# Two store buffers for the weight split, values ahead of the pieces on TensorE, table reads and gate picks moved: a Perceiver layer on one core

## The chip, the cores and the metric

The kernel runs on one core of a Trainium2 chip. The metric is the device time of one execution in microseconds (us). Engines are named as in the profile: PE is TensorE's matmul side and PEld its weight loads, DVE is VectorE, ACT is ScalarE, POOL is GpSimd, SP is SyncE, which here only issues DMAs.

## The reference, cut to what matters

128 batches of 32 tokens with 256 features pass through three residual layers: a cross attention over 257 context rows with 16 heads and a relative bias, a cumulative attention pooling, and a mixture of 8 experts of which each token takes two.

```python
x = x + xattn(layernorm(x), ctx, wq, wk, wv, wo, rel_bias)      # softmax(q k + bias) v, then wo
x = x + pool(layernorm(x), Wk, bk, Wka, bka, Wv, bv, gamma, beta)
#   w = exp(key_att / 16); cumsum over tokens of (w / cumsum(w)) * keys, times values
x = x + moe(layernorm(x), gate_w, w1, w2, w3)
#   logits -> top 2 of 8 experts, sparse-mixer gates; out = sum gate * (silu(x w1) * (x w3)) w2
```

## The kernel before, in words

All matrix products that need it are made exact to about float32 by splitting both factors into a high and a low part (names `_hi`, `_lo`) and summing three products (helper `exact3`, line 97).

**Attention stage.** One loop over steps `n`, 160 of them; the first 128 carry one batch each. The order of work on each engine is written out by hand, and semaphores join the engines. In step `n`:

- PE: `scores(n)` (L556), `weigh(n-1)` (probabilities times values, L581), `keys_of(n+1)` (the product pk), then `pieces(n)`, then `values_of(n+1)` (the product pv), then `turn(n)` (transposes of the probabilities, L570). `scores(n+1)` waits in `wait_pieces_read(n)` until what the pieces left in PSUM has been read.
- ACT: `high_ctx(n+2)` (L791), the exponentials (L806), `high_k(n+1)` (L796), the reads of the pieces, `high_unit` (L894), `keep_v(n+1)` (L801), `keep_prT(n)` (L812), which `weigh(n)` waits for.
- DVE: `biased(n)` (bias and minimum, L988), `own_heads(n-1)`, the statistics, scans and routing of the pieces, `low_k(n+1)` (L966), and the other half of the transposed probabilities (L1002).
- POOL: `low_ctx(n+2)` (L408), `masked_q(n+1)` (L418 to L425), `low_unit` (L476), then the pieces' own work (inverse roots, `join_last`, `scale_attention`, products, scatters).
- SP: loads of context, stores and loads of units and statistics.

**Pieces** are the work of other layers for a group of 16 batches (four tiles of 128 tokens): projection of queries, output projection, pooling, logits and ranks. Each is given to a step by its constant `K_...` or `Q_...`, so they come back every 16 steps; a step is called by its place in this cycle, `n % 16`.

**Units.** The experts' weights are split once, in the shade of the attention loop: 96 units of 128 x 512. `units_at(n)` gives a unit to three steps in four. For one unit SP loads `unit_raw` (two buffers), ACT writes the high part (`high_unit`, step n), POOL the low part (`low_unit`, step n+1), and SP stores both (`store_unit`, step n+1) and loads the unit after next. `unit[0]` and `unit[1]` are one buffer each, so `high_unit(w)` waits in ACT's queue until unit w-1 has been stored.

**Expert stage.** 71 tiles of 128 rows, sorted by expert. PE takes for tile t: `up(t,0)`, `down(t-1,1)`, `turn_x(t+1)`, `turn_h(t,0)`, `up(t,1)`, `down(t,0)`, `turn_h(t,1)`. DVE multiplies, splits and adds (`gated`, `keep_y`, `keep_xT`, `keep_hT`) and finds gate and owner of each row (`pick_gate`, L1567 to L1571). POOL gathers the rows of the output (L1369), issues two conditional loads of the next expert's weights (`load_next`, L1358), whose source, target and condition it reads from tables into registers, and scatters the sums back (L1374). A gather waits for the scatter before it.

Of the kernel before, what the change touches and what calls it, by code (L numbers as in the profile page):

```python
# [17 lines left out]
F32 = mybir.dt.float32  # L18
# [7 lines left out]
P = 128  # L26
B, T, D = 128, 32, 256
S = 257
# [125 lines left out]
def attention_programs(nc, d, m, ctx, sems):  # L154


    if True:
# [3 lines left out]
        def sb(name, shape, dt=F32):  # L161
            return ctx.enter_context(nc.sbuf_tensor(name, shape, dt))
# [3 lines left out]

        prT = sb("prT", [P, SC, GROUPS, P])
        v = sb("v_all", [P, 2, SC, D])
        sc = sb("scores_biased", [P, 2, GROUPS, S])
        wk, wv, wq = split("wk", [P, CH, D]), split("wv", [P, CH, D]), split("wq", [P, CH, D])  # L170
        negbias = sb("negbias_all", [P, GROUPS, S])
        raw = sb("ctxT_all", [P, RING, CH, SK])
# [10 lines left out]
        rsum = sb("rsum", [P, 2, GROUPS])  # L183
        heads = sb("weighed_by_head", [P, CH, HPG, T])
        unit_raw = sb("unit_raw", [P, 2, 512])
        unit = split("unit", [P, 512])
        qxT = split("qxT", [P, CH, GTOK])

        m["x"] = sb("x_all", [P, TILES, D])
# [111 lines left out]
        def sync(sp):  # L301
# [49 lines left out]
            def store_unit(w):  # L351
                sp.wait_ge(s_ulo, w + 1)
                at = 512 * (w % 12)
                for part in range(2):
                    row = PARTS * (w // 12) + PARTS // 2 * part + at // PCOLS
                    sp.dma_start(d["wsplit"][row, :, at % PCOLS:at % PCOLS + 512], unit[part][:].bitcast(F32)).then_inc(s_ust, 16)

            def store_x2(c):
                sp.wait_ge(s_x2, pairs(c + 1))
# [43 lines left out]
        def gpsimd(pool):  # L403
# [69 lines left out]

            def low_unit(w):
                pool.wait_ge(s_uhi, w + 1)
                pool.tensor_tensor(unit[1][:], unit_raw[:, w % 2], unit[0][:].bitcast(F32), ALU.subtract).then_inc(s_ulo, 1)  # L476

            def scatter(c, i):
                pool.wait_ge(s_slot, c + 1)
# [13 lines left out]
            for n in range(STEPS):  # L493
                if 0 < n <= B:
                    keep_last(n - 1)
                if n + 2 < B:
                    low_ctx(n + 2)
                if n + 1 < B:
                    masked_q(n + 1)
                for w in units_at(n - 1):  # L500
                    low_unit(w)
                if n == 0:
                    q_root(1)
                for q in q_due(n, Q_STATS, 1):
                    q_root(q)
                for c in due(n, K_ROOT1):
                    scale_offset(c, 0)
                for c in due(n, K_ROOT2):
                    scale_offset(c, 1)
                for c in due(n, K_LAST):  # L510
                    join_last(c)
                for c in due(n, K_SCALE):
                    scale_attention(c)
                for c in due(n, K_EXK):
                    exp_keys(c)
                for c in due(n, K_R):
                    apply_values(c)
                for i in range(GT):
                    for c in due(n, K_SCATTER + i):
                        if i < SIZES[c]:  # L520
                            scatter(c, i)
                if n == B + K_SCALE:
                    pool.wait_ge(s_attn, B)
                    pool.wait_ge(s_rinv, B)
                    pool.wait_ge(s_ust, 2 * 16 * UNITS)
                    load_whole(pool, d, m, 0)

        def tensor(pe):
# [240 lines left out]
            for n in range(STEPS):  # L769
                if n < B:  # L770
                    if n:
                        wait_pieces_read(n - 1)
                    scores(n)
                if 0 < n <= B:
                    weigh(n - 1)
                if n + 1 < B:
                    keys_of(n + 1)
                if n == K_STAT + END[0]:
                    pe.wait_ge(s_pool, 80)
                    pe.wait_ge(m["s_wo"], 16 * HPG * GROUPS)  # L780
                pieces(n)
                if n + 1 < B:
                    values_of(n + 1)
                if n < B:
                    turn(n)

        def scalar(act):
# [15 lines left out]
            def exps(n):  # L803
                for g in range(GROUPS):
                    act.wait_ge(s_biased, GROUPS * n + g + 1)
                    act.activation(pr[:, n % 2, g, :], sc[:, n % 2, g, :], ACT.Exp, bias=nmax[:, n % 2, g:g + 1],  # L806
                                   scale=-1.0, accum_out=rsum[:, n % 2, g:g + 1]).then_inc(s_exp, 1)

            def keep_prT(n):
# [80 lines left out]

            def high_unit(w):
                act.wait_ge(s_uraw[w % 2], 16 * (w // 2 + 1))
                after(act, s_ust, 2 * 16 * w)
                act.copy(unit[0][:], unit_raw[:, w % 2]).then_inc(s_uhi, 1)  # L894

            act.wait_ge(s_small, 64)
            act.copy(wq[0][:], wq_raw).then_inc(s_wqh, 1)
# [13 lines left out]
            for n in range(STEPS):  # L911
# [13 lines left out]
                if n == 8:  # L925
                    act.wait_ge(s_pool, 80)
                    act.mul(bka16[:], vecs[:, 4, :], float(D) ** -0.5).then_inc(s_bka, 1)
                    act.wait_ge(s_bka, 1)
                for c in due(n, K_STAT):
                    keep_stats(c, banks(c, n))  # L930
                for c in due(n, K_Z):
# [21 lines left out]
                    route_exp(c)  # L953
                for w in units_at(n):
                    high_unit(w)
                if n + 1 < B:
                    keep_v(n + 1)
                if n < B:
                    keep_prT(n)

        def vector(dve):
# [21 lines left out]
            def biased(n):  # L983
                for g in range(GROUPS):
                    dve.wait_ge(s_scmm, GROUPS * n + g + 1)
                    after(dve, s_exp, GROUPS * (n - 2) + g + 1)
                    alone(dve, m)
                    dve.tensor_tensor_reduce(out=sc[:, n % 2, g, :], in0=psc[g][:, 0:S], in1=negbias[:, g, :],  # L988
                                             scale=1.0, scalar=3.0e38, op0=ALU.add, op1=ALU.min,
                                             accum_out=nmax[:, n % 2, g:g + 1]).then_inc(s_biased, 1)  # L990

# [269 lines left out]
def expert_programs(nc, d, m, ctx, sems):  # L1261


    if True:
# [74 lines left out]
        def gpsimd(pool):  # L1339
            pool.wait_ge(m["s_xout"], 16 * NG)  # L1340
            pool.wait_ge(m["s_wload"], 16 * PARTS)
            pool.wait_ge(s_xl[0], 16)
            pool.wait_ge(s_xl[1], 16)
            load_whole(pool, d, m, 1)
            pool.wait_ge(s_tabled, 3)
            pool.wait_ge(s_plain, 1)

            def table(name, t, top):
                return pool.value_load(m[name][0:1, bass.ds(t, 1)], min_val=0, max_val=top)  # L1349

            def load_next(t):
                pool.wait_ge(s_w2, NFH * t + 1)
                pool.wait_ge(m["s_wload"], 2 * 16 * PARTS + 32 * t)
                alone(pool, m)
                for n in ("part", "whole"):
                    count = 1 if n == "part" else PARTS
                    src, to = table(n + "_src", t, PARTS * E - count), table(n + "_dst", t, 2 * PARTS - count)
                    pool.dma_start(m["wbuf"][:, bass.ds(to, count), :], d["wsplit"][bass.ds(src, count)].rearrange("j p n -> p j n"),  # L1358
                                   cond=table(n + "_some", t, 1), bounds_check="skip_entire_dma").then_inc(m["s_wload"], 16)

            def pair(J):
                for u in range(2):
                    t = 2 * J + u
                    if not is_tile(t):
                        continue
                    pool.wait_ge(s_own, t + 1)
                    after(pool, s_added, 16 * t)
                    alone(pool, m)
                    pool.indirect_dma_start(ysb[:, u, :], None, d["out"], bass.IndirectOffsetOnAxis(owner[:, u, :], 0),  # L1369
                                            bounds_check=TOKENS - 1, oob_is_err=False).then_inc(s_base, 16)  # L1370
                    load_next(t)
                    pool.wait_ge(s_yk, t + 1)
                    alone(pool, m)
                    pool.indirect_dma_start(d["out"], bass.IndirectOffsetOnAxis(owner[:, u, :], 0), ysb[:, u, :], None,  # L1374
                                            bounds_check=TOKENS - 1, oob_is_err=False).then_inc(s_added, 16)
            peeled(pool, PAIRS, pair, 1, 2)
            pool.wait_ge(s_added, 16 * ETILES)
            pool.wait_ge(m["s_wload"], 2 * 16 * PARTS + 32 * ETILES)  # L1378
# [117 lines left out]
        def vector(dve):  # L1496
# [102 lines left out]
            def pair(J):  # L1599
                for u in range(2):  # L1600
# [5 lines left out]
                        keep_y(J - 1 if u == 0 else J, t - 1, (u + 1) % 2)  # L1606
                    if is_tile(t + 1):
                        keep_xT(t + 1, (u + 1) % 2)
                    keep_hT(t, 0)
                    gated(t, 1)  # L1610
                    keep_hT(t, 1)
                    if is_tile(t + 1):
                        pick_gate(J + u, t + 1, (u + 1) % 2)
            peeled(dve, PAIRS, pair, 1, 2)
            keep_y(PAIRS - 1, ETILES - 1, U_LAST)

# [3 lines left out]
def build(nc, d):  # L1620
# [4 lines left out]
    with ExitStack() as ctx:  # L1625
# [3 lines left out]
        def sem(name):  # L1629
# [16 lines left out]
            "s_on": sem("constants_loaded"),  # L1646
            "s_ctx": [sem(f"ctx_loaded{r}") for r in range(RING)],
            "s_wload": sem("expert_weights_loaded"),
            "s_ust": sem("unit_stored"),
            "s_pad": sem("pad_row_ready"),  # L1650
            "s_xout": sem("x2_stored"),
            "s_scat": sem("rows_scattered"),
# [87 lines left out]
```

## Time and profile before

| what | us |
|---|---|
| median of 3 runs (1992.34 to 2002.42) | 1992.64 |
| the profiled execution | 1993.17 |
| its span, first to last instruction | 1991.5 |
| PE busy, share of the span | 1721.4, 86% |
| POOL, DVE, ACT busy, share of the span | 973.5, 1086.2, 895.4; 49%, 55%, 45% |

The span lies 1.7 us inside the profiled execution's own time. A line number is that of the kernel before. A bracket such as `[1.72 <-ACT prT L812]` says how long the engine was idle ahead of the instruction and what ended that. Matmuls are pipelined, so a busy PE is not one at its peak; a granted clock (PEclk) of 1.00 is 2.4 GHz, of 0.5 would be 1.2 GHz throughout.

### The profile page before, as it was taken

The page shows a single profiled execution, that of the slowest core. Times are in us where ns is not written, and L with a number is a line of the kernel's source. Part 1 is how long each engine was busy: PE and PEld are TensorE (multiplying, and loading weights), DVE is VectorE, ACT ScalarE, POOL GpSimd, SP SyncE. Part 2 cuts the span into 40 slices and gives each one's busy share as a digit, 9 for nine tenths or more (in the row PEclk, how much of TensorE's full clock was granted, in tenths as well). Part 3 has the DMA queues.
Part 4 walks back from the last instruction along what each step waited for, and adds up shares of the span by engine and source line. Part 5 has one row for each costly group of instructions (what it writes and reads, how often), then busy time and mean ns, then how long its engine had stood idle before and what let it go on. Part 6 is the DMA issues. An engine that isn't in the chain of part 4 may idle for free. (4 is left out here: it accounts for less than half of the span.)

```text
span 1991.5 us, 44543 instructions
## 1 busy us (share of the span) xinstructions
PE 1721.4 (86%) x12685; PEld 1504.0 (76%) x12686; DVE 1086.2 (55%) x3093; ACT 895.4 (45%) x2199; POOL 973.5 (49%) x1570
## 2 busy tenths in 40 slices
PE   5788888988988978978888885599999999999997
PEld 4687777767777767768767764488888888888887
DVE  4455575775775775775765676534333333343443
ACT  3565656655655656556655642122222222222222
POOL 3466657577576577586586574222222222222222
PEclk8888998988988999989988987699999999999999
DMA  5434334334335235234334224513232433324110
GB/s 160 133 108 127 112 91 125 95 117 125 95 114 135 85 113 143 86 117 132 91 113 129 97 96 176 184 44 134 75 127 70 164 104 102 132 74 159 37 43 13
DMA packets 129250, 217.93 MB, mean 109 GB/s; under 512 B 19352, under 2 KB 82382, under 8 KB 125008
## 3 DMA queue, kind: packets, MB, share of 16 engines
q1 hardware_dynamic: 114032, 139.77, 24.1%
q0 software_dynamic: 14496, 75.81, 10.6%
q8 instruction: 74, 1.21, 0.3%
q10 hardware_dynamic: 576, 0.54, 0.1%
q14 instruction: 72, 0.59, 0.1%
HBM read 664.24 MB, written 74.28 MB: 371 GB/s over the span
## 5 line engine op out<-in xcount | busy, mean ns | idle before, releaser
L97 PE MATMUL p<-wbuf,xT_hi 128*128 x1136 | 368.5, 406 | 1.0 <-DVE xT_lo L1576 1.0
L408 POOL TENSOR_TENSOR ctxT_lo<-ctxT_all,ctxT_hi 128x512 fp32r<-128x512 f32 x128 | 165.4, 1292 | 364.6 <-ACT ctxT_hi L791 364.4
L581 PE MATMUL ppt<-prT,v_all 128*64 128x128 f32 x2048 | 165.5, 312 | 140.8 <-ACT prT L812 140.8
L806 ACT ACTIVATE pr<-scores_biased,nmax 128x257 f32<-128x257 f32 x512 | 254.7, 502 | 51.9 <-DVE nmax L988 51.9
L581 PEld LDWEIGHTS ppt<-prT,v_all 128*64 128x64 f32 x2048 | 129.9, 156 | 163.1 <-ACT prT L812 154.2
L97 PEld LDWEIGHTS p<-wbuf,xT_hi 128*128 128x128 f32 x1136 | 205.5, 190 | 39.6 <-issue 1.4
L97 PE MATMUL p<-wbuf,xT_lo 128*128 x568 | 224.0, 394 | 0.0
L97 PE MATMUL py<-wbuf,hT_hi 128*128 x1136 | 212.4, 285 | 12.4 <-DVE hT_lo L1580 11.7
L97 PEld LDWEIGHTS py<-wbuf,hT_hi 128*128 128x128 f32 x1136 | 184.4, 191 | 31.3 <-issue 22.0
L988 DVE CUSTOM_DVE_ANT_0 scores_biased<-psc,negbias_all 128x257 f32<-128x257 f32 x512 | 188.1, 422 | 34.7 <-PE psc L556 14.5
L1479 ACT CAST hT_hi<-phT 128x512 fp32r<-128x512 f32 x142 | 83.4, 587 | 235.0 <-PE phT L1408 229.7
L1580 DVE TENSOR_TENSOR hT_lo<-phT,hT_hi 128x512 fp32r<-128x512 f32 x142 | 97.7, 688 | 144.4 <-ACT hT_hi L1479 144.2
L97 PE MATMUL pk<-ctxT_hi,wk_hi 128*128 128x256 f32 x512 | 173.7, 339 | 0.0
L1369 POOL DMA_INDIRECT ysb<-out_x,owner x71 | 72.9, 1026 | 204.1 <-DMA out_x<-ysb,owner 96.3
L97 PE MATMUL pv<-wv_hi,ctxT_hi 128*128 128x256 f32 x512 | 163.2, 319 | 5.9 <-DVE nmax L988 5.9
L1593 DVE TENSOR_TENSOR h<-g,p 128x512 f32<-128x512 f32 x142 | 97.5, 687 | 128.8 <-PE p L97 112.8
L894 ACT CAST unit_hi<-unit_raw 128x512 fp32r<-128x512 f32 x96 | 59.3, 618 | 235.0 <-DMA split_weights<-unit_lo 222.9
L97 PE MATMUL py<-wbuf,hT_lo 128*128 x568 | 161.0, 284 | 0.0
L1002 DVE COPY prT<-ppt 128x512 f32<-128x512 f32 x128 | 87.6, 684 | 131.2 <-PE ppt L570 130.7
L97 PE MATMUL pk<-ctxT_lo,wk_hi 128*128 128x256 f32 x512 | 158.0, 309 | 0.0
L97 PE MATMUL pk<-ctxT_hi,wk_lo 128*128 128x256 f32 x512 | 157.3, 307 | 0.0
L1358 POOL DMA_DIRECT2D wbuf<-split_weights x142 | 18.8, 132 | 276.4 <-issue 276.4
(244 smaller groups left out, 4409.5 us busy)
## 6 DMA issues: line engine op xcount, KB each, us to landing
wbuf<-split_weights POOLq DMA_DIRECT2D x71, 6144.0 KB
wbuf<-split_weights POOLq DMA_DIRECT2D x79, 1536.0 KB
ctxT_all<-in_ctxT SPq DMA_DIRECT2D x128, 256.0 KB, 2.8
unit_raw<-in_w SPq DMA_DIRECT2D x96, 256.0 KB, 3.1
split_weights<-unit_hi SPq DMA_DIRECT2D x96, 256.0 KB
split_weights<-unit_lo SPq DMA_DIRECT2D x96, 256.0 KB
xt<-xs_scratch SPq DMA_DIRECT2D x71, 132.5 KB, 2.2
stat_spread<-stat_scratch SPq DMA_DIRECT2D x56, 128.0 KB, 4.8
```

The costliest lines, as they stand in the source:

```text
L97: mm = pe.matmul(out, stationary[a], moving[b], start=(first and i == 0), stop=(last and i == len(EXACT) - 1))
L408: pool.tensor_tensor(ctxT[1][:, n % 2], raw[:, n % RING], ctxT[0][:, n % 2].bitcast(F32), ALU.subtract).then_inc(s_cl, 1)
L581: mm = pe.matmul(ppv[GD * side:GD * (side + 1), P * pair:P * (pair + 1)], v[:, n % 2, c, GD * g:GD * (g + 1)], prT[:, c, g, :], start=(c = ...
L806: act.activation(pr[:, n % 2, g, :], sc[:, n % 2, g, :], ACT.Exp, bias=nmax[:, n % 2, g:g + 1], scale=-1.0, accum_out=rsum[:, n % 2, g:g + ...
L894: act.copy(unit[0][:], unit_raw[:, w % 2]).then_inc(s_uhi, 1)
L988: dve.tensor_tensor_reduce(out=sc[:, n % 2, g, :], in0=psc[g][:, 0:S], in1=negbias[:, g, :], scale=1.0, scalar=3.0e38, op0=ALU.add, op1=AL ...
L1002: dve.tensor_copy(prT[:, 1, :, :].rearrange("p g q -> p (g q)"), ppt[1][:]).then_inc(s_ptk[1], 1)
L1358: pool.dma_start(m["wbuf"][:, bass.ds(to, count), :], d["wsplit"][bass.ds(src, count)].rearrange("j p n -> p j n"), cond=table(n + "_some" ...
L1369: pool.indirect_dma_start(ysb[:, u, :], None, d["out"], bass.IndirectOffsetOnAxis(owner[:, u, :], 0), bounds_check=TOKENS - 1, oob_is_err= ...
L1479: act.copy(hT[0][:, hf, :], phT[hf][:]).then_inc(s_hTh, 1)
L1580: dve.tensor_tensor(hT[1][:, hf, :], phT[hf][:], hT[0][:, hf, :].bitcast(F32), ALU.subtract).then_inc(s_hTk, 1)
L1593: dve.tensor_tensor(h[:, hf, :], g[:, hf, :], p3[hf][:], ALU.mult).then_inc(s_gated, 1)
```

## The change

Five edits, with the same instructions on every engine but for semaphores:

1. `scores_biased` loses its second buffer, and `biased(n)` then waits for the exponentials of step n-1; the room goes to a second buffer of `unit_hi` and of `unit_lo`, with a store semaphore for each. `high_unit(w)` now waits for the store of unit w-2.
2. PE: `values_of(n+1)` goes ahead of `pieces(n)`.
3. ACT: `keep_v(n+1)` goes ahead of the reads of the pieces and of `high_unit`.
4. POOL, expert stage: the six table reads of `load_next(t)` go ahead of the wait for the tile's owner, and so of the gather.
5. DVE, expert stage: `pick_gate(t)` goes from the end of tile t-1 to tile t, behind `keep_xT(t+1)`.

```diff
-        sc = sb("scores_biased", [P, 2, GROUPS, S])
+        sc = sb("scores_biased", [P, GROUPS, S])
-        unit = split("unit", [P, 512])
+        unit = split("unit", [P, 2, 512])
...
-  sp.dma_start(d["wsplit"][row, ...], unit[part][:].bitcast(F32)).then_inc(s_ust, 16)
+  sp.dma_start(d["wsplit"][row, ...], unit[part][:, w % 2].bitcast(F32)).then_inc(s_ust[w % 2], 16)
...
             pieces of PE, step n:
-                pieces(n)
                 if n + 1 < B:
                     values_of(n + 1)
+                pieces(n)
                 if n < B:
                     turn(n)
...
             def high_unit(w):
                 act.wait_ge(s_uraw[w % 2], 16 * (w // 2 + 1))
-                after(act, s_ust, 2 * 16 * w)
-                act.copy(unit[0][:], unit_raw[:, w % 2]).then_inc(s_uhi, 1)
+                after(act, s_ust[w % 2], 2 * 16 * (w // 2))
+                act.copy(unit[0][:, w % 2], unit_raw[:, w % 2]).then_inc(s_uhi, 1)
...
             ACT, step n, behind high_k(n + 1):
+                if n + 1 < B:
+                    keep_v(n + 1)
                 for c in due(n, K_STAT):
                     keep_stats(c, banks(c, n))
...
                 for w in units_at(n):
                     high_unit(w)
-                if n + 1 < B:
-                    keep_v(n + 1)
                 if n < B:
                     keep_prT(n)
...
-                    after(dve, s_exp, GROUPS * (n - 2) + g + 1)
+                    after(dve, s_exp, GROUPS * (n - 1) + g + 1)
...
             POOL, expert stage, tile t:
+                    where = places(t)
                     pool.wait_ge(s_own, t + 1)
                     after(pool, s_added, 16 * t)
                     pool.indirect_dma_start(ysb[:, u, :], None, d["out"], ...).then_inc(s_base, 16)
-                    load_next(t)
+                    load_next(t, where)
...
             DVE, expert stage, tile t:
                         keep_xT(t + 1, (u + 1) % 2)
+                    if not (isinstance(J, int) and J == 0 and u == 0):
+                        pick_gate(J, t, u)
                     keep_hT(t, 0)
                     gated(t, 1)
                     keep_hT(t, 1)
-                    if is_tile(t + 1):
-                        pick_gate(J + u, t + 1, (u + 1) % 2)
```

## Rows read from the trace of the kernel before

**Rows 1.** Waits, whole span: engine, line, releaser, us in total, times, longest.

```profile
ACT unit_hi L894 <- DMA split_weights<-unit_lo: 222.9, 64, 7.4
...
PE ppt L581 <- ACT prT L812: 140.8, 62, 11.1
...
DVE weighed_gates L1567 <- DMA out_x<-ysb,owner: 49.9, 32, 2.7
```

**Rows 2.** Timeline around the end of step 86: start, us, engine, line, operation.

```profile
806.20 0.43 SPq L356 DMA_DIRECT2D split_weights<-unit_lo  x1
...
806.75 1.03 PE L570 MATMUL ppt<-consts,pr 128*128 128x128 f32 x8
...
808.78 0.62 ACT L894 CAST unit_hi<-unit_raw 128x512 fp32r<-128x512 f32 x1 [4.45 <-DMA split_weights<-unit_lo]
...
809.78 0.59 ACT L812 COPY prT<-ppt 128x512 f32<-128x512 f32 x1
...
810.42 1.09 PE L581 MATMUL ppt<-prT,v_all 128*64 128x128 f32 x16 [1.72 <-ACT prT L812]
```

**Rows 3.** Busy us by stretch: steps 3 to 15, steps 16 to 126.

```profile
64.28:169.48 105.20, 89.92 (x793) 81.90 (x792) 55.84 (x182) 61.23 (x169) 61.42 (x115) 0.87 0.35 105
169.48:1179.47 1009.99, 860.84 (x7349) 751.24 (x7349) 674.55 (x1980) 595.68 (x1575) 688.17 (x1087) 0.93 0.38 112
```

**Rows 4.** PE's waits, steps 16 to 126, and last row steps 3 to 15.

```profile
PE ppt L581 <- ACT prT L812: 113.1, 54, 5.9
...
PE ppt L581 <- ACT prT L812: 15.0, 6, 3.5
```

**Rows 5.** Busy us by step (PE, PEld, DVE, ACT, POOL; PEclk): steps 97, 98, 99, 110, 111.

```profile
905.40:911.22 5.82, 5.82 (x61) 5.35 (x60) 5.13 (x17) 4.78 (x14) 3.68 (x8) 1.00 0.82 229
911.22:917.93 6.71, 6.71 (x69) 6.24 (x68) 6.12 (x21) 4.58 (x13) 5.79 (x9) 1.00 1.05 229
917.93:929.88 11.95, 8.77 (x67) 7.79 (x66) 3.98 (x13) 7.12 (x18) 11.78 (x14) 0.86 0.43 138
...
1021.58:1030.02 8.44, 5.91 (x63) 5.40 (x62) 8.09 (x17) 3.51 (x11) 7.40 (x13) 1.00 0.41 121
1030.02:1039.58 9.56, 8.61 (x60) 7.90 (x60) 5.98 (x15) 4.67 (x13) 7.26 (x10) 0.64 0.25 79
```

**Rows 6.** Timeline of POOL in steps 98 and 99, first and last of 16.

```profile
912.13 1.28 POOL L408 TENSOR_TENSOR ctxT_lo<-ctxT_all,ctxT_hi 128x512 fp32r<-128x512 f32 x1 [2.14 <-ACT ctxT_hi L791]
...
925.44 0.74 POOL L425 TENSOR_TENSOR qbd_lo<-qbd_f,qbd_hi 128x256 fp32r<-128x256 f32 x1
```

**Rows 7.** Timeline of ACT at the end of step 97.

```profile
910.46 0.59 ACT L801 COPY v_all<-pv 128x512 f32<-128x512 f32 x1 [0.31 <-PE pv L97]
910.94 0.59 ACT L812 COPY prT<-ppt 128x512 f32<-128x512 f32 x1
```

**Rows 8.** PE's waits from 1370 us on, expert stage.

```profile
PE phT L1408 <- DVE h L1593: 10.3, 17, 0.9
PE py L97 <- DVE hT_lo L1580: 9.6, 14, 2.8
```

**Rows 9.** DMA issues of the page: KB each, median us from issue to landing.

```profile
unit_raw<-in_w SPq DMA_DIRECT2D x96, 256.0 KB, 3.1
```

**Rows 10.** Timeline of the expert stage: POOL over one tile, PE's turns of rows.

```profile
1604.58 1.03 POOL L1369 DMA_INDIRECT ysb<-out_x,owner  x1 [2.36 <-DVE owner L1569]
...
1606.41 0.38 PE L1389 MATMUL pxT<-consts,xt 128*128 128x128 f32 x2
...
1607.00 0.04 POOL L1358 DMA_DIRECT2D wbuf<-split_weights  x1 [1.39 <-issue]
...
1609.40 0.04 POOL L1358 DMA_DIRECT2D wbuf<-split_weights  x1 [2.36 <-issue]
...
1613.76 1.02 POOL L1369 DMA_INDIRECT ysb<-out_x,owner  x1 [2.37 <-DMA out_x<-ysb,owner]
...
1615.96 0.38 PE L1389 MATMUL pxT<-consts,xt 128*128 128x128 f32 x2
```

More of the change, by code:

```diff
@@ L355, in store_unit @@
                     row = PARTS * (w // 12) + PARTS // 2 * part + at // PCOLS
-                    sp.dma_start(d["wsplit"][row, :, at % PCOLS:at % PCOLS + 512], unit[part][:].bitcast(F32)).then_inc(s_ust, 16)
+                    sp.dma_start(d["wsplit"][row, :, at % PCOLS:at % PCOLS + 512], unit[part][:, w % 2].bitcast(F32)).then_inc(s_ust[w % 2], 16)
             def store_x2(c):
@@ L475, in low_unit @@
                 pool.wait_ge(s_uhi, w + 1)
-                pool.tensor_tensor(unit[1][:], unit_raw[:, w % 2], unit[0][:].bitcast(F32), ALU.subtract).then_inc(s_ulo, 1)
+                pool.tensor_tensor(unit[1][:, w % 2], unit_raw[:, w % 2], unit[0][:, w % 2].bitcast(F32), ALU.subtract).then_inc(s_ulo, 1)
             def scatter(c, i):
@@ L524, in gpsimd @@
                     pool.wait_ge(s_rinv, B)
-                    pool.wait_ge(s_ust, 2 * 16 * UNITS)
+                    for stored in s_ust:
+                        pool.wait_ge(stored, 16 * UNITS)
                     load_whole(pool, d, m, 0)
@@ L805, in exps @@
                     act.wait_ge(s_biased, GROUPS * n + g + 1)
-                    act.activation(pr[:, n % 2, g, :], sc[:, n % 2, g, :], ACT.Exp, bias=nmax[:, n % 2, g:g + 1],
+                    act.activation(pr[:, n % 2, g, :], sc[:, g, :], ACT.Exp, bias=nmax[:, n % 2, g:g + 1],
                                    scale=-1.0, accum_out=rsum[:, n % 2, g:g + 1]).then_inc(s_exp, 1)
@@ L985, in biased @@
                     dve.wait_ge(s_scmm, GROUPS * n + g + 1)
-                    after(dve, s_exp, GROUPS * (n - 2) + g + 1)
+                    after(dve, s_exp, GROUPS * (n - 1) + g + 1)
                     alone(dve, m)
-                    dve.tensor_tensor_reduce(out=sc[:, n % 2, g, :], in0=psc[g][:, 0:S], in1=negbias[:, g, :],
+                    dve.tensor_tensor_reduce(out=sc[:, g, :], in0=psc[g][:, 0:S], in1=negbias[:, g, :],
                                              scale=1.0, scalar=3.0e38, op0=ALU.add, op1=ALU.min,
@@ L1349, in table, with places, load_next @@
                 return pool.value_load(m[name][0:1, bass.ds(t, 1)], min_val=0, max_val=top)
-            def load_next(t):
+            def places(t):
+                return [(table(n + "_src", t, PARTS * E - count), table(n + "_dst", t, 2 * PARTS - count),
+                         table(n + "_some", t, 1), count) for n, count in (("part", 1), ("whole", PARTS))]
+            def load_next(t, where):
                 pool.wait_ge(s_w2, NFH * t + 1)
@@ L1354, in load_next @@
                 alone(pool, m)
-                for n in ("part", "whole"):
-                    count = 1 if n == "part" else PARTS
-                    src, to = table(n + "_src", t, PARTS * E - count), table(n + "_dst", t, 2 * PARTS - count)
+                for src, to, some, count in where:
                     pool.dma_start(m["wbuf"][:, bass.ds(to, count), :], d["wsplit"][bass.ds(src, count)].rearrange("j p n -> p j n"),
-                                   cond=table(n + "_some", t, 1), bounds_check="skip_entire_dma").then_inc(m["s_wload"], 16)
+                                   cond=some, bounds_check="skip_entire_dma").then_inc(m["s_wload"], 16)
             def pair(J):
@@ L1648, in build @@
             "s_wload": sem("expert_weights_loaded"),
-            "s_ust": sem("unit_stored"),
+            "s_ust": [sem("unit_stored0"), sem("unit_stored1")],
             "s_pad": sem("pad_row_ready"),
```

## The prediction, written before the changed kernel was run

> **What bounds the kernel now.** I read the waits of the whole span first [rows 1], then one place of the longest wait in order of time [rows 2], then stretches and single steps with busy times and clock [rows 3 to 5].
>
> The waits name a chain [rows 1]. ACT waits 222.9 us, at 64 of 96 units, for the store of the previous low part, and PE waits 140.8 us, 62 times, ahead of its product with the values, for ACT's copy of the transposed probabilities. [rows 2] show that these are one thing. The store of unit w-1 is issued at 806.20; `high_unit(w)` starts only at 808.78, 2.6 us later, after ACT has been idle for 4.45 us; behind it in ACT's queue stand `keep_v` and `keep_prT`, so the copy starts at 809.78 and PE's product at 810.42, having waited 1.72 us. The wait feeds itself: the late copy makes the next step's `high_ctx` late, that POOL's `low_ctx`, `masked_q` and `low_unit`, and that the next store. Only the step without a unit breaks the circle.
>
> An undisturbed step is PE's: step 97 takes 5.82 us with PE busy for 5.82 [rows 5]. Some steps of the cycle are slower for other reasons. In step 110 (place 14 of 16) DVE is busy 8.09 of 8.44 us, because `low_k`, for which the next scores wait, stands behind reciprocals and a scan. The PE idle there also costs clock: in step 111 the granted clock is 0.64 [rows 5], most of it at 1.2 GHz instead of 2.4.
>
> In the expert stage PE is nearly always busy; from 1370 us on it waits 10.3 + 9.6 us for DVE [rows 8].
>
> **The change, part by part.**
>
> *Second unit buffers.* `high_unit(w)` then waits for the store of w-2, issued about a step or more before; at 5.8 us a step [rows 5] and 2.6 us from issue to release [rows 2] it has landed. SP issues the load of the raw unit w+2 right behind the store of w, and it lands in 3.1 us [rows 9], also inside the step ahead of `high_unit(w+2)`. I take it as hidden, and keep the other end as a rival. What the stall is worth:
> - Steps 16 to 126: PE's waits for the copy are 113.1 us [rows 4].
> - The clock after them: mean 0.93 over 860.8 busy us [rows 3]. If a share x runs at half speed, 1 - x/2 = 0.93, x = 0.14, 120 us slow, 60 us to be had. Not all: place 15 is slow behind DVE's wait at place 14, which stays. There x = 2 x 0.36 = 0.72 of 8.61 us [rows 5], 6.2 us slow, 3.1 us lost; six such steps keep 19, and 41 come back.
> - Gross: 113 + 41 = 154 us. Steps 3 to 15: 15.0 us of waits [rows 4], and clock 0.87 over 89.9 busy us [rows 3], x = 0.26, 23 us slow, 12 back: 27 us.
>
> What is late next takes some of it (the 1010 us hold 111 steps, 6.9 cycles of 16):
> - POOL, places 2 and 3. It works from 912.13 to 926.18 (the end of the last row of [rows 6]), 14.05 us with hardly a gap, on step 98's `low_ctx`, `masked_q`, unit and `join_last`, and then on what the scores of step 100 wait for. Its first instruction can start about 1.8 us into step 98 (0.9 us in these rows; ACT's copy then ends some 0.85 us later by the reordering below). So the two steps take at least 15.9 us. They took 6.71 + 11.95 = 18.7, and PE alone would need 6.71 + 7.5 = 14.2 (8.77 busy at 0.86 [rows 5]: 2.5 slow, 1.2 back). 1.7 us a cycle stay.
> - ACT's tail, below: 0.6 us a cycle.
> So 2.3 x 6.9 = 16 us are taken back, and some 2 us of the early 27. Net: 154 - 16 = 138, and 25.
>
> *One scores buffer.* `biased(n)` needs the exponentials of step n-1, for which `turn(n-1)` has waited before `scores(n)` start. Nothing; were it not covered, the row of L988 would show ACT as its releaser.
>
> *Pieces behind values, `keep_v` ahead of the reads.* PE's sum is the same. What changes is the cover of the reads. A piece's result used to be read while PE did values and `turn`; now only `turn` (1.03 us [rows 2]) lies between the piece's end and the next scores. One read as long as the copy of [rows 7], 0.59, fits. Two in a row with a DVE subtraction behind each (the queries' split, place 2) would stick out by about 0.9 us, but POOL is later there anyway. Then the tail: a read 0.6 to 0.7, `high_unit` 0.62, `keep_prT` 0.59, about 1.9 us; `weigh` starts behind `turn` and the scores, 1.03 + 0.92 us (in [rows 2] `turn` ends at 807.78, and the scores where PE's wait of 1.72 begins, 808.70). So it just fits; 0.1 to 0.2 us at four places, 0.6 a cycle, is my value. In steps without a piece `high_unit` used to fill a gap of ACT's ahead of `keep_v`, which still waited 0.31 us for PE [rows 7]; now it stands behind, `keep_prT` moves back with it, and that is the 0.85 us above. Bounds: 0, and the whole tail uncovered (the third rival).
>
> *Expert stage.* `pick_gate` at the end of tile t-1 waited for the scatter before, 49.9 us in all [rows 1], with `gated` and so PE's transposes queued behind it. At its new place the scatter that it needs is a whole tile old; its three small instructions delay `keep_hT(t,0)` by some 0.5 us, which `up(t,1)` hides on PE (uncovered it would be 0.5 a tile). SP's next load of rows waits for it too, and has most of a tile left. POOL's circle is gather, two loads, scatter, gather: 1604.58 to 1613.76, 9.2 us, against 9.55 us from one turn of rows on PE to the next [rows 10]; a slower landing puts POOL past the tile. Ahead of the two loads lie 1.39 + 2.36 = 3.75 us of idle, with the table reads in it. Under the scatter's landing (2.37) they add at most 1.4 us ahead of the gather, and take more out behind it. I take the shorter circle: PE's 19.9 us [rows 8] go, with clock and start-up in the ratio above (41 to 113) 27; I take 25. Bounds: 27, and a loss, if the reads lengthen the circle, to 10 us in each of 71 tiles, 32 us.
>
> **Sum.** 138 + 25 + 25 = 188 us off the profiled execution's 1993.2, which stands 0.5 us over the median shown: 1805 us. Start and tail of the attention stage stay.
>
> **A rule against it.** All POOL work of the loop, 688 of 1010 us [rows 3], has to fit into about 872. In [rows 6] `low_ctx` takes 1.28 us while DVE works, so nothing there shows a block. The Trainium skill (SBUF — State Buffer, Who interferes with whom) says that a VectorE instruction with two SBUF inputs and a GpSimd instruction that reads SBUF shut each other out; by that rule denser steps would lengthen both, as in the first rival.
>
> **The rivals.**
> - *POOL or DVE becomes the bound in more places.* For: POOL's share rises from 68 to 79%, DVE's from 67 to 77% (674.6 of 872 [rows 3]), and POOL has 11.78 us of work in step 99, DVE 8.09 in step 110 [rows 5]. Against: most steps have under 7. If nine heavy places a cycle each stall 1 us more, 62 us come back: 1867.
> - *The unit's circle closes again through the raw load.* SP has one queue; if the load lands after ACT reaches `high_unit`, ACT waits under another name. Against: the raw buffer is double already, and 3.1 us is short. Half to nearly all of the loop's 163 us stay: 1885 to 1965.
> - *Slower: ACT's tail is uncovered in every step.* If reads, `high_unit` and `keep_prT` behind the late pieces found no cover, each step would carry 1.9 us more: 1.9 x 111 = 211 us against 188 gained, 2016. It decides from 188 / 111 = 1.7 us a step on. Against: `turn` and scores are 1.95 us of PE's own [rows 2].
>
> **How the numbers follow.** Forecast (1770 to 1850): 0.72. First rival (1850 to 1890): 0.12. Second (1885 to 1965): 0.08. Third: 0.04. Under 1770, if place 14 and its slow clock go too: 0.04. The range 1770 to 1870 takes the forecast and the nearer part of the first rival, about 0.8. Half a per cent, 10 us, is about what a measurement of this kernel can tell from no change: faster 0.94, same 0.02, slower 0.04.
>
> **What would show it.** ACT's wait at L894 for the store is gone or below 20 us; PE's wait at L581 for ACT is below 30 us; steps 96 to 111 take about 126 us (before, 893.6 to 1039.6, 146); place 14 still has PE waiting for `low_k`, place 3 for `masked_q`. In the expert stage the wait of L1567 is gone and PE's waits at L1408 and L97 are below 10 us. I am wrong if L894 waits for `unit_raw`, if L581's wait stays with a read of a piece ahead of it on ACT, or if L556 waits for reads of pieces at most places.

## The result, and the profile after

The changed kernel takes 1810.93 us (median of 3 runs, 1805.66 to 1811.99) against 1992.64 us (1992.34 to 2002.42) for the kernel before: a ratio of 0.9067, 95% interval 0.9017 to 0.9117, about 9.3% less time. The profiled execution spans 1810.3 us, before it was 1991.5. In the code after, the lines of the attention stage from PE's on are numbered one higher (POOL's, up to L483, keep their numbers) and those of the expert stage three to four higher: L581 is L582, L894 is L895, L1567 is L1571.

The page gives, for each engine, busy time, share of the span and instructions, and further down the granted clock of TensorE in 40 slices.

```profile
span 1810.3 us, 44576 instructions
...
PE 1657.8 (92%) x12685; PEld 1453.0 (80%) x12686; DVE 1081.1 (60%) x3093; ACT 901.4 (50%) x2199; POOL 969.8 (54%) x1570
...
PEclk8899999999999999999999876999999999999999
```

PE is busy for 92% of the span now, and its clock stays at nine tenths or more in every slice (45 us each) but the first two and a dip of three, from 996 to 1131 us, around the end of the attention stage; the expert stage begins at 1112.42. The waits of the whole span answer to [rows 1]. ACT's wait for the store has no row any more. All that is left of ACT's waiting at that line is

```profile
ACT unit_hi L895 <- DMA unit_raw<-in_w: 13.0, 3, 11.3
```

of which the 11.3 us lie at the start of the program. PE's waits, whole span:

```profile
PE psc L557 <- POOL qbd_lo L425: 31.6, 22, 3.7
...
PE ppt L582 <- ACT prT L813: 11.3, 1, 11.3
...
PE py L97 <- DVE hT_lo L1584: 5.3, 5, 1.8
```

The product with the values waits for ACT's copy of the probabilities once, 57 us after the start, instead of 62 times. What leads the list is another wait, ahead of the scores, for POOL's low part of the queries (`masked_q`). The timeline at the end of step 86 (queues of SP and ACT) answers to [rows 2]:

```profile
704.36 0.43 SPq L356 DMA_DIRECT2D split_weights<-unit_lo  x1
...
705.48 0.61 ACT L895 CAST unit_hi<-unit_raw 128x512 fp32r<-128x512 f32 x1
...
705.99 0.59 ACT L813 COPY prT<-ppt 128x512 f32<-128x512 f32 x1
```

`high_unit` begins 1.12 us after that store was issued, not 2.6, and without a wait: the store it needs is the one before that, issued at 696.79. Now the stretches of [rows 3], steps 3 to 15 and 16 to 126 (columns: length; busy time of PE, PEld, DVE, ACT, POOL; granted clock; DMA share; GB/s):

```profile
65.64:145.24 79.60, 79.04 (x793) 72.09 (x793) 54.49 (x182) 61.19 (x169) 61.02 (x114) 1.00 0.44 134
145.24:1024.81 879.57, 817.78 (x7349) 710.01 (x7349) 670.05 (x1980) 601.34 (x1575) 687.56 (x1089) 0.98 0.43 129
```

The first went from 105.20 to 79.60 us, the second from 1009.99 to 879.57. Where the 130.4 us of the second come from can be added up. The waits for the copy, 113.1 us [rows 4], are gone. PE is busy for 43.1 us less with the same 7349 products, since the clock is 0.98 instead of 0.93. Against these 156.2 us stand PE's new waits in this stretch:

```profile
PE psc L557 <- POOL qbd_lo L425: 29.6, 21, 3.7
PE psc L557 <- DVE kT L967: 21.7, 20, 3.8
PE psc L557 <- DVE qxT_lo L1041: 4.6, 6, 0.8
PE psc L557 <- ACT hT_all L857: 1.7, 6, 0.3
```

POOL's 29.6 us were 2.4 before, the reads of pieces (4.6 + 1.7) were nothing, and DVE's `low_k` fell from 30.1 to 21.7. That is 25.1 us given back net, and 156.2 - 25.1 = 131.1, the measured sum within 1 us. Single steps 97, 98, 99, 110 and 111, for [rows 5]:

```profile
779.92:785.76 5.84, 5.84 (x62) 5.37 (x62) 5.05 (x17) 4.03 (x13) 3.68 (x8) 1.00 0.77 203
785.76:793.31 7.55, 6.78 (x70) 6.23 (x69) 5.79 (x22) 6.49 (x18) 6.05 (x11) 1.00 0.94 257
793.31:801.34 8.03, 7.35 (x66) 6.50 (x67) 4.43 (x14) 7.09 (x19) 7.95 (x11) 1.00 0.35 112
...
881.46:891.12 9.66, 5.91 (x60) 5.39 (x61) 8.80 (x17) 5.65 (x15) 9.13 (x12) 0.98 0.30 98
891.12:899.68 8.56, 7.31 (x60) 6.70 (x61) 6.93 (x16) 4.76 (x13) 7.09 (x12) 0.82 0.49 156
```

Step 99 fell from 11.95 to 8.03 us. In this cycle step 98 rose from 6.71 to 7.55 and step 110 from 8.44 to 9.66. The rise of step 98 is there in every cycle: the seven steps of place 2 take 51.1 us where they took 46.1. That of step 110 is not: the seven steps of place 14 fell from 60.0 to 57.8 us. PE's wait for POOL lies elsewhere. Of the 21 waits, 7 with 9.5 us are in place 3 and 13 with 19.5 us in places 13 to 15; in the four cycles from step 32 on these three places wait 3.7 to 5.1 us a cycle for it, in the cycle shown only 0.6. POOL in steps 98 and 99, the same two instructions as in [rows 6]:

```profile
787.18 1.29 POOL L408 TENSOR_TENSOR ctxT_lo<-ctxT_all,ctxT_hi 128x512 fp32r<-128x512 f32 x1 [2.91 <-ACT ctxT_hi L792]
...
800.51 0.74 POOL L425 TENSOR_TENSOR qbd_lo<-qbd_f,qbd_hi 128x256 fp32r<-128x256 f32 x1
```

From 787.18 to 801.25 POOL needs 14.07 us, as before (14.05), and the next scores begin at 801.34, right behind it. ACT at the end of step 97, for [rows 7], in its new order:

```profile
784.99 0.59 ACT L802 COPY v_all<-pv 128x512 f32<-128x512 f32 x1 [0.83 <-PE pv L97]
785.47 0.62 ACT L895 CAST unit_hi<-unit_raw 128x512 fp32r<-128x512 f32 x1
785.99 0.59 ACT L813 COPY prT<-ppt 128x512 f32<-128x512 f32 x1
```

In the expert stage (from the first turn of rows to PE's end) 715.84 us became 689.02. From 1220 us on, PE's wait for DVE's `hT_lo` is 3.5 us, 4 times, where [rows 8] had 9.6 us in 14 waits and 10.3 us for `h`. POOL over one tile, for [rows 10]:

```profile
1441.15 1.02 POOL L1378 DMA_INDIRECT out_x<-ysb,owner  x1 [3.11 <-DVE ysb L1590]
1445.84 1.02 POOL L1373 DMA_INDIRECT ysb<-out_x,owner  x1 [3.67 <-issue]
1446.36 0.58 POOL L1361 DMA_DIRECT2D wbuf<-split_weights  x2
1450.29 1.01 POOL L1378 DMA_INDIRECT out_x<-ysb,owner  x1 [3.34 <-DVE ysb L1590]
1455.44 1.03 POOL L1373 DMA_INDIRECT ysb<-out_x,owner  x1 [4.15 <-issue]
```

The 1.39 + 2.36 us that stood ahead of the two loads are now ahead of the gather, 3.67 to 4.15 us of "issue", while the scatter lands, and POOL then waits over 3 us for DVE. So here it is no longer POOL's circle that paces the tile.

### The profile page after: what moved, and what is told of

Read it like the earlier page. It is cut to its first block, busy times and chain, and to the rows that moved or that the text cites. A ratio compares the mean times of both kernels' runs of the same rounds, so it can differ in the third digit from the quotient of the medians.

```text
span 1810.3 us, 44576 instructions
## 1 busy us (share of the span) xinstructions
PE 1657.8 (92%) x12685; PEld 1453.0 (80%) x12686; DVE 1081.1 (60%) x3093; ACT 901.4 (50%) x2199; POOL 969.8 (54%) x1570
## 4 chain that ended last, share of the span: by engine, by line
PE 44%; POOL 22%; issue 12%; DMA 5%; DVE 5%; SPq 1%; POOLq 0%; ACT 0%; DVEq 0%; ACTq 0%
PE p L97 18%; PE py L97 10%; POOL ctxT_lo L408 5%; POOL qbd_hi L418 3%; POOL qbd_f L418 3%; PE phT L1412 3%; POOL unit_lo L476 3%; POOL qbd_lo L425 2%; PE pk L97 2%; POOL xs_scratch L483 2%; DMA out_x<-ysb,owner 2%; PE pv L97 2%; DMA ysb<-out_x,owner 2%; PE ppt L582 2%; PE psc L557 2%
## 5 line engine op out<-in xcount | busy, mean ns | idle before, releaser
L1373 POOL DMA_INDIRECT ysb<-out_x,owner x71 | 72.8, 1026 | 294.6 <-issue 176.4
L989 DVE CUSTOM_DVE_ANT_0 scores_biased<-psc,negbias_all 128x257 f32<-128x257 f32 x512 | 188.2, 423 | 59.9 <-PE psc L557 41.1
L1378 POOL DMA_INDIRECT out_x<-ysb,owner x71 | 72.6, 1023 | 218.6 <-DVE ysb L1590 217.7
L557 PE MATMUL psc<-kT,qbd_hi 64*128 64x258 f32 x1024 | 115.6, 313 | 66.8 <-POOL qbd_lo L425 31.6
L582 PE MATMUL ppt<-prT,v_all 128*64 128x128 f32 x2048 | 150.4, 293 | 12.4 <-ACT prT L813 11.3
L97 PE MATMUL pk<-ctxT_hi,wk_hi 128*128 128x256 f32 x512 | 159.8, 312 | 0.0
L557 PEld LDWEIGHTS psc<-kT,qbd_hi 64*128 64x128 f32 x1024 | 84.4, 193 | 92.0 <-issue 34.7
L97 PE MATMUL pk<-ctxT_lo,wk_hi 128*128 128x256 f32 x512 | 145.4, 284 | 0.0
L97 PE MATMUL pk<-ctxT_hi,wk_lo 128*128 128x256 f32 x512 | 145.0, 283 | 0.0
L97 PE MATMUL pv<-wv_hi,ctxT_lo 128*128 128x256 f32 x512 | 144.2, 282 | 0.0
L97 PE MATMUL pv<-wv_lo,ctxT_hi 128*128 128x256 f32 x512 | 143.9, 281 | 0.0
```

Of the source, the lines that this page charges most:

```text
L97: mm = pe.matmul(out, stationary[a], moving[b], start=(first and i == 0), stop=(last and i == len(EXACT) - 1))
L557: mm = pe.matmul(psc[g][:, 0:SP2], qbd[a][r:r + GD, n % 2, g // 2, :, :].rearrange("p h t -> p (h t)"), kT[b][r:r + GD, n % 2, g // 2, :], ...
L582: mm = pe.matmul(ppv[GD * side:GD * (side + 1), P * pair:P * (pair + 1)], v[:, n % 2, c, GD * g:GD * (g + 1)], prT[:, c, g, :], start=(c = ...
L989: dve.tensor_tensor_reduce(out=sc[:, g, :], in0=psc[g][:, 0:S], in1=negbias[:, g, :], scale=1.0, scalar=3.0e38, op0=ALU.add, op1=ALU.min, ...
```

## The experiments

The theory after the result: the second unit buffers carry the whole gain of the attention loop, the earlier table reads the gain of the expert stage, and what is given back goes to POOL's `masked_q`. The rivals: the order of the pieces carries part of the loop's gain, or `pick_gate`'s place that of the expert stage. The lines shown are cut to the core of each edit.

**Only the buffers.** The kernel before, with the second unit buffers and the single scores buffer.

```
-                act.copy(unit[0][:], unit_raw[:, w % 2])
+                act.copy(unit[0][:, w % 2], unit_raw[:, w % 2])
-                after(act, s_ust, 2 * 16 * w)
+                after(act, s_ust[w % 2], 2 * 16 * (w // 2))
```

> The kernel before with the second unit buffers (and the single scores buffer) alone; old order on PE and ACT, old expert stage. Theory: the store wait carries the whole gain of the attention loop, so steps 16 to 126 take 870 to 885 us instead of 1010 and the whole about 1836 us (1993 less 130 less 25), with the expert stage as before; ACT's wait at L894 under 20 us. Rival (the order is needed with the buffers): half of it or less, 1900 us or more. Rival (the raw load closes the circle): L894 waits for unit_raw, over 1890 us.

Measured: 1818.14 us (1815.46 to 1826.81), ratio 0.9111, 0.9068 to 0.9155. The loop's stretch, step 98 of it, and PE's wait for POOL in the loop:

```profile
144.92:1005.08 860.16, 810.44 (x7349) 707.95 (x7349) 667.51 (x1980) 597.53 (x1574) 683.07 (x1087) 0.99 0.44 132
...
771.99:778.72 6.73, 6.73 (x71) 6.26 (x70) 6.08 (x21) 5.79 (x16) 5.80 (x9) 1.00 1.02 257
...
PE psc L557 <- POOL qbd_lo L425: 16.3, 12, 3.2
```

The buffers alone take the whole of the loop's gain, here even more than the full change (860.16 against 879.57 us) and more than the 870 to 885 us expected, so the whole is 18 us under the expected 1836. Step 98 keeps its 6.73 us, all PE, and POOL's wait is 16.3 instead of 29.6 us. ACT waits for the raw unit for 16.3 us in the whole span, 13.7 of them at the start: the raw load does not take the store's place. The expert stage stays at 715.31 us. This run has the single scores buffer too; DVE has no wait of L989 for ACT in it, nor in the full change.

**Only the order.** The kernel before, with pieces behind values and `keep_v` ahead of the reads.

```
-                pieces(n)
                 if n + 1 < B:
                     values_of(n + 1)
+                pieces(n)
```

> The kernel before with the order alone: values ahead of the pieces on PE, keep_v ahead of the reads and of high_unit on ACT; one unit buffer. Theory: the store wait goes on, but only keep_prT and no longer keep_v stands behind it, so each of about 55 waiting steps is some 0.5 us shorter: 27 us, about 1965 us, L894 still waiting over 180 us. Rival (the order carries the gain): 1860 us or less. Rival (uncovered reads cost): slower than 1993.

Measured: 1975.47 us, ratio 0.9900 (0.9862 to 0.9937). ACT's wait, and the end of one step:

```profile
ACT unit_hi L894 <- DMA split_weights<-unit_lo: 156.3, 59, 6.0
...
795.57 0.62 ACT L894 CAST unit_hi<-unit_raw 128x512 fp32r<-128x512 f32 x1 [3.23 <-DMA split_weights<-unit_lo]
...
796.09 0.58 ACT L812 COPY prT<-ppt 128x512 f32<-128x512 f32 x1
```

With `keep_v` ahead of the wait only the copy of the probabilities is left behind it. The wait falls from 222.9 to 156.3 us (over 180 was expected), and the loop gives 14 us (995.92). The order helps where the wait exists, and less than the 27 us expected. The 1% is not added to that of the buffers, which remove the wait itself.

**Only the expert stage, and its two parts.** First both parts:

> The kernel before with the two edits of the expert stage alone (table reads ahead, pick_gate moved). Theory: the attention stage as before, the expert stage 27 us shorter, about 1966 us; DVE's wait at L1567 gone. Rival (the expert stage gained only because the stage ahead left it in another state): under 10 us, over 1983.

Measured: 1974.62 us, 0.9889 (0.9852 to 0.9926); the stage takes 689.79 us, 26 less. Then the table reads alone:

```
+                    where = places(t)
                     pool.wait_ge(s_own, t + 1)
...
-                    load_next(t)
+                    load_next(t, where)
```

> The kernel before with the table reads of load_next ahead of the gather alone; pick_gate stays at the end of tile t-1. Theory A (pick_gate's wait for the scatter in DVE's queue was what held PE, the reads only shorten POOL's circle): POOL's circle is shorter, so the scatter ends sooner and most of the wait goes too: 15 to 27 us off, 1966 to 1978 us. Theory B (pick_gate's place is the cause and the reads are neutral or worse, since they stand ahead of the gather): within 8 us of before or slower.

And `pick_gate`'s new place alone:

```
+                    if not (isinstance(J, int) and J == 0 and u == 0):
+                        pick_gate(J, t, u)
                     keep_hT(t, 0)
...
-                    if is_tile(t + 1):
-                        pick_gate(J + u, t + 1, (u + 1) % 2)
```

> The kernel before with pick_gate moved alone; the table reads stay behind the gather. Theory (the table reads ahead of the gather shorten POOL's circle, and that alone gives the 27 us of the expert stage): POOL's circle stays long, the landing of the gather holds keep_y instead of pick_gate, and under 8 us come off. Rival (the move alone is as good, so that either edit is enough): 15 to 27 us.

Measured: the reads alone 1970.48 us, 0.9884 (0.9833 to 0.9936), stage 688.38, the whole gain of this part. With the reads alone `pick_gate`, at its old place, waits 6.5 us for the scatter instead of 49.9:

```profile
DVE weighed_gates L1570 <- DMA out_x<-ysb,owner: 6.5, 8, 1.4
```

`pick_gate` alone 2007.25 us (2001.64 to 2012.71), 1.0043 (1.0026 to 1.0060), stage 729.63 in its profiled execution, 13.8 us worse. The expectation of up to 8 us off missed: by itself the edit costs time. Two rows of that kernel's waits:

```profile
PE py L97 <- DVE hT_lo L1580: 36.8, 22, 4.3
...
DVE ysb L1586 <- DMA ysb<-out_x,owner: 113.6, 45, 6.4
```

DVE's wait for the scatter in `pick_gate`, 49.9 us [rows 1], is gone; its wait for the gather in `keep_y`, which also stands ahead of `keep_hT`, is 113.6 us where it was 100.6 before, and PE waits for `hT_lo` 36.8 us, where it was 11.7 in the whole stage before ([rows 8] had 9.6 from 1370 us on). PE's wait for `h` falls from 10.9 to 0.6 us, so PE waits 14.8 us more for DVE, about what the stage grew. So DVE waits less and PE more: the table reads are still in POOL's circle, and with them taken out POOL waits for DVE instead (225.6 us, 70 times, at the scatter in the run with the reads alone). Why DVE's `hT_lo` is later than before, rather than as late, is not settled.

**The old order with everything else.** If the order is worth nothing once the buffers are there, then the buffers with the new expert stage should be at least as fast as the full change.

```
+                pieces(n)
                 if n + 1 < B:
                     values_of(n + 1)
-                pieces(n)
```

> The changed kernel with the old order on PE and ACT (pieces ahead of values, keep_v behind the reads and high_unit): unit buffers and expert stage alone. Theory, from the runs of each part alone (loop 860 us against 880 in the changed kernel, expert stage 689 us): the order costs some 19 us, so about 1791 us (1785 to 1798). Rival (the order is as good as neutral, as forecast): 1805 us or more.

Measured: 1804.58 us (1795.26 to 1807.31), 0.9020 (0.8997 to 0.9042). The expected 1791 missed by 13 us: the order does not cost some 19 us, as that value took from profiles, and the time stands at the rival's 1805. The interval overlaps that of the full change. The loop's stretch and wait for POOL:

```profile
146.39:1020.72 874.33, 822.03 (x7349) 718.09 (x7349) 669.76 (x1980) 598.39 (x1574) 683.41 (x1087) 0.97 0.43 129
...
PE psc L557 <- POOL qbd_lo L425: 23.1, 14, 3.2
```

This loop is the same program as that of the run with the buffers alone, and its profiled execution took 14 us more, at 0.97 instead of 0.99 of the clock and with 7 us more wait for POOL. So the length of this loop varies by that much between two executions, and a difference of 5 or 10 us between two profiles of it proves nothing. What varies at its root stays open.

**The queries first on POOL.** If `masked_q` behind `low_ctx` is what costs, the two exchanged should take most of POOL's wait away.

```
-                if n + 2 < B:
-                    low_ctx(n + 2)
                 if n + 1 < B:
                     masked_q(n + 1)
+                if n + 2 < B:
+                    low_ctx(n + 2)
```

> The changed kernel with one swap on POOL: masked_q(n+1) ahead of low_ctx(n+2) in each step. Theory (PE waits for masked_q at places 2 to 3 and 11 to 0 because it stands behind low_ctx, which waits for ACT; it needs neither): PE's wait for qbd_lo, 29.6 us in the loop, falls under 8 us, and 15 to 25 us come off, 1786 to 1796 us. Rival (POOL's amount of work is the bound there, and its lateness goes on as lateness of low_ctx): within 6 us of 1811.

> Both: the old order on PE and ACT, and masked_q ahead of low_ctx on POOL; unit buffers and expert stage as changed. Theory: PE's wait for qbd_lo, 16.3 us in the loop with the old order, goes as well: about 1777 us (1770 to 1785), what is left being DVE's low_k (32 us). Rival: 1791 us as without the swap.

Measured: with the new order 1783.46 us (1782.14 to 1784.99), 0.8933 (0.8918 to 0.8947); with the old order 1776.25 us (1770.58 to 1778.42), 0.8892 (0.8872 to 0.8911). The loop takes 852.15 and 845.69 us. PE's waits in the loop, new order:

```profile
PE psc L557 <- DVE kT L967: 24.0, 19, 2.8
PE psc L557 <- POOL qbd_lo L425: 6.6, 4, 3.5
PE psc L557 <- DVE qxT_lo L1041: 4.6, 6, 0.8
```

POOL's wait falls from 29.6 to 6.6 us, which shows the cause; the median falls by 27 us. In the loop the 27.4 us less are 23.0 of this wait and 6.0 of PE's busy time (the clock is 0.99), less 2.3 that the wait for `low_k` grows. DVE's busy time falls too, from 670.05 to 647.20 us with the same 1980 instructions (its collisions with POOL are looked at in the next section), but PE's wait for DVE does not fall with it. The intervals of the two orders don't overlap: here, without that wait, the new order costs 7 us. 5 of them lie in place 2, whose seven steps sum to 51.1 us with it and 46.2 without, where the queries' reads show as the wait for `qxT_lo`.

**The unit first on ACT.** If the tail behind `keep_v` is what makes POOL's work late, `high_unit` ahead of `keep_v` should take that back.

```
+                for w in units_at(n):
+                    high_unit(w)
                 if n + 1 < B:
                     keep_v(n + 1)
...
-                for w in units_at(n):
-                    high_unit(w)
```

> The changed kernel with high_unit moved ahead of keep_v on ACT, into ACT's gap while PE does values; the pieces stay behind the values. Theory (the order costs because high_unit stands behind keep_v, so that keep_prT, high_ctx and with it POOL start 0.6 to 0.85 us later): PE's wait for qbd_lo falls from 29.6 to about 16 us and 10 to 14 us come off, 1797 to 1801 us; the query split's reads at place 2 still stick out. Rival (the late reads of the pieces are what costs): within 4 us of 1811.

Measured: 1804.22 us (1801.92 to 1807.08), 0.9035 (0.9019 to 0.9050), not told apart from the full change; the 10 to 14 us expected did not come. The waits show why:

```profile
PE psc L557 <- DVE kT L967: 35.3, 24, 3.8
PE psc L557 <- POOL qbd_lo L425: 8.9, 6, 3.2
```

POOL's wait falls by 20.7 us, and about 11 of them come back as the wait for `low_k` (the row counts one wait at the loop's end that the 21.7 us of the full change leave out; counted alike, it is 32.8). Place 14 sums to 61.53 instead of 57.81 us over seven steps, and the loop is 8 us shorter, 871.37.

**Without `pick_gate`, and with DVE lightened at place 14.** Both start from the old order with the queries first. One puts `pick_gate` back where it was. The other moves the first half of a scan (`pool_keys`) behind `low_k` on DVE:

```
+                for c in due(n, K_KW + 1):
+                    pool_keys(c, 1)
...
                     low_k(n + 1)
...
+                for c in due(n, K_KW):
+                    pool_keys(c, 0)
```

> Unit buffers, table reads ahead of the gather, masked_q ahead of low_ctx; old order on PE and ACT, and pick_gate at its old place. Theory (pick_gate's move is neutral once the table reads are ahead): as with it, 1776 us within 5. Rival: 8 us or more slower.

> Unit buffers, expert stage as changed, old order on PE and ACT, masked_q ahead of low_ctx, and on DVE the first half of pool_keys (place 14) moved behind low_k. Theory (place 14 is slow because low_k stands behind 4 us of other work, and the clock of place 15 goes with it): place 14 falls from 8.2 to 8.8 us to under 7, and 6 to 12 us come off 1776. Rival (DVE's amount of work from place 13 to 15 is the bound): place 15 grows by what place 14 loses, within 4 us of 1776.

Measured: without `pick_gate` 1774.93 us (1769.06 to 1777.69), 0.8887 (0.8866 to 0.8908): with the reads ahead its place makes no difference. With the scan later 1772.83 us (1772.09 to 1777.93), 0.8884 (0.8866 to 0.8903): not told apart from the version that it starts from. Steps 110 and 111 of that version, then of the one with the scan later:

```profile
855.25:863.45 8.20, 5.91 (x61) 5.39 (x61) 7.86 (x17) 5.62 (x15) 7.73 (x12) 1.00 0.46 144
863.45:871.11 7.66, 7.43 (x61) 6.71 (x61) 6.48 (x16) 4.26 (x13) 5.77 (x11) 0.78 0.53 175
```

```profile
854.38:860.38 6.00, 5.92 (x63) 5.39 (x62) 5.69 (x15) 4.96 (x14) 5.83 (x11) 1.00 0.30 92
860.38:869.02 8.64, 5.97 (x60) 5.41 (x61) 8.54 (x18) 5.45 (x15) 8.34 (x11) 1.00 0.51 160
```

Place 14 becomes PE's own 6.00 us and DVE's burden turns up one step later (8.54 of 8.64 us). Place 14 falls from 57.5 to 41.4 us over seven steps; place 15 rises from 44.3 to 50.7 over six, and place 3 to 60.69 over seven (54.75 before). Most of the 16 us are gone again, and the times don't tell the two kernels apart.

The three versions with the old order and the queries first are the fastest: about 11% under the kernel before and 2% under the full change.

## Why the prediction was right, and where its terms were off

*The circle through the store.* Right, and shown: the buffers alone give the loop's whole gain, and only with the store's wait gone does PE's wait for the copy go. The clock's part, 41 us, came out at 43.1 by PE's busy time, though not all from the places named: place 15, which was to keep 3.1 us of loss a cycle, has 0.82 over 7.31 busy us in step 111, by the same working 1.3 us of loss. The gross gain, 154, was 156.2. Steps 3 to 15 were put at 25 and gave 25.6.

*What is late next.* The step that was mis-sized: "16 us are taken back". The net was 25.1, of which 27.2 is POOL's wait for the queries, 6.3 the reads of pieces, and -8.4 `low_k`. Places 2 and 3 came out nearly as forecast: 7.55 + 8.03 = 15.58 us in the cycle from step 96, 1.4 over PE's own 14.2 where 1.7 was put. The 15.9 that they were to take "at least" was no floor: POOL began 1.42 us into step 98 and not 1.8, since ACT's copy moved by 0.51 us and not 0.85. The whole cycle took 128.3 us (771.41 to 899.68) where 126 was forecast. What the sum left out are places 13 to 15, where it had only DVE's `low_k`: 19.5 of POOL's 29.6 us lie there. And the cause could be removed: with `masked_q` ahead of `low_ctx` 27 us more come off.

*Pieces behind values, ACT's tail.* Put at 0.6 us a cycle, 4 us in all, as a loss of the tail, with the reads at nothing. In the waits it is the other way round: PE never waits for ACT's copy in the loop, while waits for the reads stand at place 2 (4.6 us) and place 8 (1.7). The forecast that two reads in a row "would stick out by about 0.9 us" at place 2, where POOL is later anyway, was right: step 98 rose by 0.84 us, and as POOL works from 787.18 to 801.25 without a gap, step 100 would have begun no sooner without them. The reads cost time once POOL is on time: with the queries first the order costs about 7 us.

*One scores buffer.* Nothing, as forecast: L989 never waits for ACT.

*The expert stage.* Size right: 25 forecast, 26.8 measured, of which 16.7 us are PE's waits for DVE (22.6 in the whole stage before, 5.9 after) and 9.6 its busy time (691.51 to 681.96). The reads take 3.67 to 4.15 us, so 1.3 to 1.8 us more than the landing of 2.37, where at most 1.4 was put. The cause was shared wrongly: the text gave the wait of `pick_gate`, 49.9 us, as much room as the reads. The reads alone give all of it; `pick_gate` alone costs 9 us of the whole time, and is neutral beside the reads. The wait of L1567 was the sign of POOL's circle, not a cost of its own: it goes with the reads alone.

*The sum.* 188 forecast; by span 1991.5 - 1810.3 = 181.2: 25.6 + 130.4 + 26.8, less 1.6 for start and tail. The forecast was 7 us too high: the loop fell 7.6 short of its 138.

*The rivals.* The raw load: refuted, ACT waits for it for 13.0 us in the whole span, 11.3 at the start. ACT's tail in every step: refuted; step 97 takes 5.84 us, PE's own. POOL or DVE in more places: this is what was seen in small, 9 us beyond the 16 of the sum and not the 62 of nine heavy places.

*The rule against it.* The sums do not show that denser steps lengthen the work of DVE and POOL: POOL's busy time in the loop is 687.56 us against 688.17, and DVE's 670.05 against 674.55, while the loop shrank by 13%. Single instructions, other than those of [rows 6], do show a block. DVE adds up the ranks of a group in four sums of 128 x 8, each with two SBUF inputs; the first row tells the shortest, the median and the longest of all 32 in ns, the others four of them beside POOL:

```profile
L1150 DVE TENSOR_TENSOR carry<-rank_parts,carry x32: 166/318/1203, 347.8 to 1099.3; 128x8 f32<-128x8 f32 x32
...
726.60 2.39 DVE L1150 TENSOR_TENSOR carry<-rank_parts,carry 128x8 f32<-128x8 f32 x4
...
727.69 1.27 POOL L476 TENSOR_TENSOR unit_lo<-unit_raw,unit_hi 128x512 fp32r<-128x512 f32 x1
```

The four take 2.39 us, where four of the shortest would take 0.7, and the last ends at 728.99, as POOL's `low_unit` ends at 728.96. The kernel before has the same (166 to 1201 ns). The rule of the Trainium skill (SBUF — State Buffer, Who interferes with whom), by which a VectorE instruction with two SBUF inputs waits for a GpSimd instruction that reads SBUF, fits these rows. What the prediction drew from it for the denser loop did not come: the collisions change with what meets what, as in the run with the queries first, and their sum did not grow.

## What to carry to other kernels

When an in-order engine waits long for a store to leave a single buffer, look at what is queued behind it: the wait's price is that of the chain that starts there. Here a second buffer removed it whole, clock included, where reordering the queue around it removed only a part. When two waits belong to the same circle of transfers, shorten the circle (here by register reads placed under a landing) before moving the wait. After a stall goes, ask of each queue whether the piece that the bound engine needs next stands behind one that is needed later; one exchange of two blocks on POOL was worth 27 us here, and the reordering of the pieces gave nothing and then cost 7.

## What the runs showed that was not expected

- The six table reads ahead of POOL's two loads take 3.67 to 4.15 us of its queue in the tiles shown (176.4 us in 45 waits over the stage), with no busy instruction to show for it ("issue"). Under the scatter's landing instead of behind the gather they gave 27 us over the stage.
- The removal of a 29.6 us wait in the loop (to 6.6) shortened it by 27 us, but the same program's loop took 860.16 us in one execution and 874.33 in another, with the clock at 0.99 and 0.97. What decides between them was not found.
- A sum of 128 x 8 on DVE takes 0.17 us at its shortest and up to 1.20 beside a POOL instruction that reads SBUF, and in the profile this stands as DVE's busy time, not as a wait.
- Lightening the step in which DVE is the limit moved the limit to the next step: 2.20 us less in step 110, 0.98 more in step 111.
